# The first cross-attention tile takes the last self-attention rows from SBUF, with its statistics ahead of the rotated keys; a key group, the key rows and two weight products stand behind the first scores

**Profile.** One profiled execution on the slowest core, in us unless ns is written; L12 is line 12 of the kernel. 1 busy time (PEld: TensorE's weight loads), 2 busy tenths in 40 slices (PEclk: granted clock), 3 DMA queues, 4 the chain that ended last, 5 costly groups with the idle time before them and its releaser, 6 DMA issues.

```text
span 341.6 us, 13173 instructions
## 1 busy us (share of the span) xinstructions
PE 317.8 (93%) x5488; PEld 267.2 (78%) x5488; DVE 279.3 (82%) x583; ACT 155.4 (45%) x327; POOL 165.5 (48%) x207
## 2 busy tenths in 40 slices
PE   8989898998999989899999999999999999999971
PEld 8777677876877468888988898898998998887750
DVE  1499887786866447889999999999999998998964
ACT  1666466564654763545245235325325424524420
POOL 1353544544434064885455464554654654544520
PEclk9999999999999999999999999999999999999995
DMA  5423344445341235344123213213303303302000
GB/s 138 137 63 85 103 141 135 136 133 140 102 124 43 68 80 126 80 94 102 46 76 94 48 49 95 65 33 94 82 17 93 93 12 71 79 17 64 2 33 31
DMA packets 23161, 27.52 MB, mean 81 GB/s; under 512 B 7680, under 2 KB 17984, under 8 KB 23104
## 3 DMA queue, kind: packets, MB, share of 16 engines
q1 hardware_dynamic: 22672, 26.61, 30.1%
q10 hardware_dynamic: 432, 0.09, 0.1%
HBM read 12.53 MB, written 4.19 MB: 49 GB/s over the span
## 4 chain that ended last, share of the span: by engine, by line
PE 58%; DVE 16%; DMA 10%; issue 7%; POOL 4%; ACT 3%; SPq 2%; POOLq 0%; DVEq 0%; ACTq 0%
PE banks L1050 15%; PE banks L968 14%; PE quad L989 8%; DMA xall<-x 8%; PE quad L1021 4%; PE quad L1003 4%; PE banks L955 3%; PE quad L948 2%; DVE rs L1212 2%; DVE xh L1195 2%; POOL pn L300 1%; DVE sm L1202 1%; PE banks L780 1%; DMA q_sw<-q_sin 1%; POOL sd L293 1%
## 5 line engine op out<-in xcount | busy, mean ns | idle before, releaser
L300 POOL TENSOR_TENSOR pn<-pe,ri 128x512 f32<-128x512 f32 (+1 forms) x32 | 46.4, 1450 | 53.8 <-DVE ri L1216 53.8
L293 POOL TENSOR_TENSOR sd<-sm,mx 128x512 f32<-128x512 f32 (+1 forms) x32 | 46.4, 1452 | 53.1 <-DVE mx L1208 52.9
L1050 PE MATMUL banks<-wvo,kx 128*128 128x256 f32 x256 | 61.7, 387 | 0.1
L683 ACT ACTIVATE pt<-quad 128x512 f32<-128x512 f32 x32 | 17.5, 595 | 86.9 <-PE quad L1003 86.9
L1050 PEld LDWEIGHTS banks<-wvo,kx 128*128 128x128 f32 x256 | 46.1, 190 | 5.6 <-ACT kx L702 0.3
L610 ACT ACTIVATE kx<-banks,parity 128x256 f32<-128x256 f32 x64 | 25.1, 476 | 27.5 <-PE banks L788 27.5
L968 PE MATMUL banks<-qct,wq_latent 96*128 96x128 f32 x256 | 34.0, 276 | 0.0
L989 PE MATMUL quad<-kall,qq 64*64 64x64 f32 x2048 | 33.7, 220 | 0.3 <-issue 0.3
L1212 DVE TENSOR_REDUCE rs<-pe 128x16 f32<-128x512 f32 (+2 forms) x33 | 30.2, 914 | 3.9 <-ACT pe L591 3.9
L989 PEld LDWEIGHTS quad<-kall,qq 64*64 64x64 f32 x2048 | 31.4, 135 | 2.4 <-issue 0.6
L788 PE MATMUL banks<-xt,wqkv 128*128 128x128 f32 x256 | 32.8, 281 | 0.5 <-ACT xt L579 0.5
(11 more groups left out here) (128 smaller groups left out, 574.7 us busy)
## 6 DMA issues: line engine op xcount, KB each, us to landing
q_sw<-q_sin SPq DMA_DIRECT2D x64, 128.0 KB, 2.3
xall<-x SPq DMA_DIRECT2D x16, 128.0 KB
x_dram<-x SPq DMA_DIRECT2D x16, 128.0 KB
qq<-w_o SPq DMA_DIRECT2D x8, 256.0 KB, 3.4
xall<-x_dram SPq DMA_DIRECT2D x16, 128.0 KB, 2.4
out<-res SPq DMA_DIRECT2D x16, 128.0 KB, 2.2
kall<-kall SPq DMA_DIRECT2D x8, 128.0 KB, 2.4
wqkv<-w_qkv_t SPq DMA_DIRECT2D x3, 256.0 KB, 5.2
```

The lines of the kernel that those rows point to most:

```text
L293: eng.tensor_tensor(heads_in(sd, p, width, half), heads_in(sm, p, width, half), mx[:, p, some, None].to_broadcast([P, some.stop - some.sta ...
L300: eng.tensor_tensor(heads_in(pn, p, width, half), heads_in(pe, p, width, half), ri[:, p, some, None].to_broadcast([P, some.stop - some.sta ...
L1050: final = eng.matmul(b_y, ctxo[:, p, h, :], wvo[:, h, :], start=h == 0, stop=h == HP - 1)
```

**Timings so far.**

| what | value |
|---|---|
| time, median of 3 runs | 343.4 us (343.33 to 343.62) |
| profiled execution's own time | 343.63 us |
| its span | 341.6 us |
| busy share, TensorE | 93% |
| busy share, VectorE | 82% |
| busy share, GpSimd | 48% |
| busy share, ScalarE | 45% |
| last self result (VectorE) | starts at 111.76 us, takes 0.44 us |
| its store to DRAM, from issue to landing | 3.22 us, from 112.21 us |
| TensorE busy in 120 to 132 us | 11.40 of 12.00 us |
| TensorE busy in 132 to 149 us | 15.37 of 17.00 us |
| TensorE busy in 149 to 311 us | 161.43 of 162.00 us |

**Reference program.**

```
x = x + self_attn(layernorm(x))                   # causal over l (32), for each n, 16 heads of 16
x = x + cross_attn(layernorm(x), ctx, seg)        # below
x = x + ffn(layernorm(x))                         # RMS norm, 8-bit rows, ternary weight, bias

def cross_attn(q, kv, seg):                       # batch l (32), queries and keys over n (64)
    kv_c   = kv @ W_kvc                           # 64 latent features
    q_c    = q @ W_dq                             # 96
    q_nope, q_rope = q_c @ W_uq, rope(q_c @ W_qr)
    k_nope, v      = kv_c @ W_uk, kv_c @ W_uv     # folded into W_uq and W_o by products of weights
    k_rope = rope(kv_c @ W_kr)
    scores = (q_nope . k_nope + q_rope . k_rope) * scale     # masked to a window around seg
    return (softmax(scores) @ v) @ W_o
```

**Modification.** The last two self tiles' rows go into the first cross tile from SBUF (`take_rows`), the other 56 rows of each position are read from DRAM earlier. VectorE does the first tile's statistics ahead of `rope_keys(0)`, and tile 2's standardising behind tile 0's row maxima. The steps -2 to 0 of TensorE and ScalarE are written out (`step_begin`): key group 3 goes behind the rotary queries of tile 0, and key rows 0 and 1 and the product 9 go behind the scores of tile 0. Half of w_o moves from `qq` to `tail`, which shares its room with four buffers of the feed-forward part.

```diff
@@ -74,6 +74,11 @@
     return 8 * (t - p + 2)
 
 
+def loaded(t, p):
+
+    return nth(t, p) - 16 * (p == 0)
+
+
 def sweep(step):
...
@@ -131,7 +136,11 @@
 
 
         qq = sb("qq", [P, 2, 2, HP, P])
-        wo = qq[:, :, :, :, :].rearrange("p a c h t -> p (a c h t)").rearrange("p (h e) -> p h e", h=H)
+        tail = sb("tail", [P, 4, 2, E])
+
+        hr, hc, ffs, res = (tail[:, i, :, :] for i in range(4))
+        wo_in = [qq[:, 0, :, :, :].rearrange("p c h t -> p (c h t)").rearrange("p (g h e) -> p g h e", g=2, h=4),
+                 tail[:, :, :, :].rearrange("p i a e -> p (i a e)").rearrange("p (g h e) -> p g h e", g=2, h=4)]
 
         wq_latent = sb("wq_latent", [QC, HP, 2 * KVC])
         wq_rope = sb("wq_rope", [QC, HP, 2 * R])
...
@@ -303,9 +309,14 @@
 
 
 
-        product_kinds = [("ternary", 0), ("gamma", 0), ("keys", 0)] + [("queries", g) for g in range(4)] + [("values", g) for g in (1, 0, 3, 2)]
+        product_kinds = [("ternary", 0), ("gamma", 0), ("keys", 0)] + [("queries", g) for g in range(4)] + [("values", g) for g in (1, 0, 2, 3)]
 
         product_turns = {(NT - 1, 0): range(0, 3), (NT - 1, 1): (3, 4), (NT, 1): (5, 6)}
+        def take_rows(eng, t, p, b):
+
+            eng.wait_ge(a_x1, t + 1)
+            eng.dma_start(xall[N * b + NPT * t:N * b + NPT * t + NPT, 0, :], x1[b:P:L, p, :]).then_inc(first_in, 16)
+
         block = ctx.enter_context(nc.Block())
 
         @block.sync
...
@@ -385,7 +396,7 @@
             def load_wo(g, n):
 
                 half = slice(2 * n, 2 * n + 2)
-                eng.dma_start(wo_parts[:, g, half, :], wo_heads[g][:, half, :]).then_inc(in_wo, 16)
+                eng.dma_start(wo_in[g // 2][:, g % 2, half, :], wo_heads[g][:, half, :]).then_inc(in_wo, 16)
 
             def store_x1(t, p):
                 eng.wait_ge(a_x1, t + 1)
...
@@ -412,8 +423,20 @@
                     load_x(i + 3, 1 - p)
                 load_weights(i)
                 load_weights_late(i)
+                if i == NT:
+
+                    for q in range(2):
+                        eng.wait_ge(x1_out[q], 16 * (NT // 2 - 1))
+                    for b in range(BPT):
+                        eng.dma_start(xall[N * b:N * b + N - 2 * NPT, 0, :], x1_dram[b, 0:N - 2 * NPT, :]).then_inc(first_in, 16)
                 for t, parity_t in self_finished(i, p):
+                    if last(t):
+                        for b in range(BPT):
+                            take_rows(eng, t, parity_t, b)
                     store_x1(t, parity_t)
+                if i == NT:
+                    for b in range(BPT):
+                        take_rows(eng, NT - 2, 0, b)
 
             sweep(step_a)
...
@@ -441,8 +464,6 @@
                     eng.dma_start(q_sw[to, :, :], q_sin[half, :, :]).then_inc(q_swapped, 16)
 
             def step_b(i, p):
-                if i == -2:
-                    load_b(0, p)
                 if live(i + 3):
                     load_b(i + 3, 1 - p)
                 if i == -1:
...
@@ -450,9 +471,9 @@
                 if live(i + 1):
                     swap_halves(i + 1)
                 if i == -1:
-                    spread_rows(0)
                     spread_keys(1)
                 if i == 0:
+                    spread_rows(0)
                     spread_rows(1)
                     spread_keys(2)
                 if i == 1:
...
@@ -731,13 +752,37 @@
                 if last(i - 2):
                     x_q_t(i - 2, p)
 
+            def step_begin(i, p):
+                if i == -2:
+                    x_t(0, p, b_xt_ps, b_qc_ps, b_xt, b_t)
+                    q_c(0, p)
+                    product_out(7)
+                if i == -1:
+                    keys_out(3)
+                    product_out(8)
+                    x_t(1, p, b_xt_ps, b_qc_ps, b_xt, b_t)
+                    queries_latent_out(0, 1 - p, 0)
+                    q_c(1, p)
+                    queries_latent_out(0, 1 - p, 1)
+                if i == 0:
+                    key_rows_out(0)
+                    product_out(9)
+                    key_rows_out(1)
+                    queries_latent_out(1, 1 - p, 0)
+                    product_out(10)
+                    x_t(2, p, b_xt_ps, b_qc_ps, b_xt, b_t)
+                    queries_latent_out(1, 1 - p, 1)
+                    q_c(2, p)
+                    key_rows_out(2)
+                    exps(0, p, N, CROSS_SCALE, b_diff, b_norm, b_exp)
+
             def step_b(i, p):
+                if i <= 0:
+                    step_begin(i, p)
+                    return
                 if i >= NT - 1:
                     step_end(i, p)
                     return
-                if i == -1:
-                    key_rows_out(1)
-                    product_out(8)
                 if i == 1:
                     key_rows_out(3)
                 if live(i - 1):
...
@@ -745,10 +790,6 @@
                     p_t(i - 1, 1 - p, 1)
                 if live(i + 2):
                     x_t(i + 2, p, b_xt_ps, b_qc_ps, b_xt, b_t)
-                if i == -2:
-                    key_rows_out(0)
-                if i == 0:
-                    product_out(10)
                 if live(i + 1):
                     queries_latent_out(i + 1, 1 - p, 0)
                 if live(i - 1):
...
@@ -757,13 +798,6 @@
                     q_c(i + 2, p)
                 if live(i + 1):
                     queries_latent_out(i + 1, 1 - p, 1)
-                if i == -2:
-                    product_out(7)
-                    keys_out(3)
-                if i == -1:
-                    product_out(9)
-                if i == 0:
-                    key_rows_out(2)
                 if live(i):
                     exps(i, p, N, CROSS_SCALE, b_diff, b_norm, b_exp)
                 if live(i - 2):
...
@@ -886,7 +920,7 @@
                         eng.wait_ge(in_wo, 16 * 8)
                     for h in heads_of:
                         c = 64 * (h % 2 ^ h // 2)
-                        final = eng.matmul(dst[c:c + KVC, (h // 2) * E:(h // 2 + 1) * E], wuv_t[:, 4 * g + h, :], wo[:, 4 * g + h, :],
+                        final = eng.matmul(dst[c:c + KVC, (h // 2) * E:(h // 2 + 1) * E], wuv_t[:, 4 * g + h, :], wo_in[g // 2][:, g % 2, h, :],
                                           start=True, stop=True)
                 if heads_of[-1] == 3:
                     final.then_inc(products_ps, 1)
...
@@ -938,9 +972,8 @@
                 if last_steps:
                     make_products(i, 1)
                 if i == NT + 1:
-                    for g in range(NG):
+                    for g in range(NG - 1):
                         keys(g)
-                    key_rows(0)
 
 
             eng.wait_ge(fills, 1)
...
@@ -1095,55 +1128,64 @@
                     turn_quantised(i - 2, p)
                     feed_forward(i - 2, p)
 
+            def step_begin(i, p):
+
+                if i == -2:
+                    transpose_x(0, p, b_xh, c_x2, 0, b_t, b_xt_ps)
+                    product(7, range(2))
+                    q_c(0, p)
+                    product(7, range(2, 4))
+                if i == -1:
+                    queries(0, 1 - p, 0, (0, 1))
+                    keys(3)
+                    product(8)
+                    transpose_x(1, p, b_xh, c_x2, 0, b_t, b_xt_ps)
+                    queries(0, 1 - p, 1, (0,))
+                    q_c(1, p)
+                    queries(0, 1 - p, 1, (1,))
+                if i == 0:
+                    queries(1, 1 - p, 0, (0, 1))
+                    scores_b(0, p)
+                    key_rows(0)
+                    product(9)
+                    key_rows(1)
+                    queries(1, 1 - p, 1, (0,))
+                    product(10)
+                    transpose_x(2, p, b_xh, c_x2, 0, b_t, b_xt_ps)
+                    queries(1, 1 - p, 1, (1,))
+                    q_c(2, p)
+                    key_rows(2)
+
             def step_b(i, p):
+                if i <= 0:
+                    step_begin(i, p)
+                    return
                 if i >= NT - 1:
                     step_end(i, p)
                     return
 
-                first = i == 0
                 if live(i + 1):
                     queries(i + 1, 1 - p, 0, (0, 1))
-                if live(i) and not first:
-                    scores_b(i, p)
-                if i == -1:
-                    key_rows(1)
-                    product(8)
-                if first:
-                    scores_b(i, p)
+                scores_b(i, p)
                 if i == 1:
                     key_rows(3)
-                if live(i - 1):
-                    turn_p(i - 1, 1 - p, 0)
-                    turn_p(i - 1, 1 - p, 1)
+                turn_p(i - 1, 1 - p, 0)
+                turn_p(i - 1, 1 - p, 1)
                 if live(i + 2):
                     transpose_x(i + 2, p, b_xh, c_x2, i - 1, b_t, b_xt_ps)
-                if i == -2:
-                    product(7, range(2))
-                if first:
-                    product(10)
```

(36 more changed lines are left out.)

**Effect.** About level: a run takes 0.47% more time than it did.

The changed kernel took 344.68 us (median of 18 runs, 343.49 to 347.36) against 343.41 us before (18 runs, 342.58 to 344.79). The ratio is 1.0047, with a 95% interval of 1.0029 to 1.0065 (the two medians alone give 1.0037): slower by some 0.4 to 0.5%. Its profiled execution took 345.69 us, 343.7 us of it the span.

A forecast was written before the change was run, and what follows sets the result against it. TensorE, nearly saturated from about 120 us, was the bound. Before the first exponentials 1.46 + 0.6 - 2.2 gave about -0.1 us; later scores work and ScalarE's order moved them from 138.93 to about 139.6 us: 344.0 us, range 342.2 to 345.2.

The forecast's parts named there:

- the load gains 1.46 us at most: First cross tile's copy on ScalarE: start at 120.41 us comes forward at most about 1.46 us, not the 2.12 us reload.
- the load part without the new order would pay: First cross tile: reload of 2.12 us leaves its way; the prediction gave no separate time for this part alone.
- key group 3 turns the gain into a loss: TensorE before the first exponentials: 1.72 us of matmuls (1.88 by its row) move from its wait into the saturated stretch.
- TensorE would wait some 0.6 us for tile 1's copy: ScalarE copies group 3 and a product right ahead of tile 1's copy; TensorE waits some 0.6 us for it.
- the first scores would come about 1 us earlier: TensorE, start of the cross half: first scores placed about 1 us earlier than in the kernel before.
- one product and two groups of key rows behind the scores delay the exponentials: Between first scores and exponentials: one more product, 1.0 us, and two groups of key rows, 0.9 us.
- the exponentials, waiting on ScalarE behind the copy of key rows 2, are on the path: ScalarE: last key rows' copy stands ahead of the exponentials, with which sums, tile 1's mask and the weighing move.
- all this adds up to 0.67 us: First exponentials move from 138.93 to about 139.6 us, the weighing with them; nothing later gives that back.
- The likeliest outcome named: Whole kernel: slower by over 0.2%, chance 0.40; within 0.2% 0.33; faster by over 0.2% 0.27.

**Why the prediction was right, and what it missed.**

The prediction said 344.0 us, slower by 0.6 us, because the change moves work out of a wait of TensorE into a stretch where TensorE is saturated. The measured time was 344.68 us against 343.41 us, 1.27 us slower: the direction and the mechanism held, and a second cost was not seen.

The main cause is that the change takes key group 3's matmuls out of TensorE's wait for ScalarE's copy of the first cross tile. With these matmuls alone put back into the wait the kernel took 342.76 us, 2.15 us less than the changed kernel in the same series (344.91 us) and 1.06 us less than the kernel before (343.82 us).

This costs time in two ways. First, the work costs where it went: by the traces the first weighing of the cross half, from which on TensorE runs almost without a gap, comes 0.46 us later after the first matmul of key group 0, the end of the self half (35.14 against 34.68 us). Second, TensorE stands idle for 1.58 us in the emptied wait, and in some executions its clock falls behind it to the lower level: of four profiles with the wait empty (three of the changed kernel, one of the changed kernel with the exponentials ahead of a copy) two show it, with the first scores 1.64 and 3.27 us later. Six matmuls without use in that wait, the order otherwise the same, took the kernel from 345.05 to 343.95 us on one chip, where the kernel before took 344.02 us.

How often the clock falls can be counted by the mean granted clock of each run. In 11 of 42 runs of the changed kernel it is as low as in the two profiles with a fall (0.984 or less), in none of 36 runs of the three kernels with that wait filled (by the six matmuls, by key group 3 put back, or by TensorE's old order) and in none of the 58 runs of the kernel before whose clock is known. These 11 runs take about 2 us more than the other 31 on the average, which is some 0.55 us per run over all 42. The other 31 are still slower than the kernel before, by 1.04, 0.61 and 0.93 us in the medians of the three series, of which the order explains 0.46 us. The rest, 0.15 to 0.6 us, is within the interval of each single comparison, about 0.6 us to either side, but has the same sign in all three, and is not explained; the six matmuls gained about as much against these runs too (343.95 against 344.95 us), so not all of what they gave back is shown to be the clock.

Point by point:

- That the load gains 1.46 us at most, since ScalarE copies key group 2 until then, was exact: the first tile's copy came 8.85 us after key group 0's first matmul before and 7.39 us after the change. The saved transfer itself was not the bound: the rows lay ready 4.5 us before that copy.
- That the load part without the new order would pay follows from the same sum, and it did: alone it took 342.99 us against 343.82 us for the kernel before. The copy came 1.02 us earlier there and not 1.46 us, since it waited for TensorE's transposes behind key group 3 in its old place.
- That key group 3 turns the gain into a loss: with its matmuls back in the wait the kernel took 342.76 us, 2.15 us less than the changed kernel in the same series, 1.14 us of it by the distance from key group 0's first matmul to the first weighing. The remainder, 1.0 us, is close to the 1.10 us that the six matmuls gave back without changing that distance.
- That TensorE would wait some 0.6 us for tile 1's copy, behind the copies of key group 3: 0.51 us. That the first scores would come about 1 us earlier: 1.24 us.
- That one product and two groups of key rows behind the scores delay the exponentials: from the first scores to the exponentials it took 8.91 us against 7.21 us, 1.70 us more where 1.9 us were put down. That the exponentials, waiting on ScalarE behind the copy of key rows 2, are on the path: put ahead of that copy they shortened the way from the scores to the weighing by 0.97 us, and the kernel took 343.77 us, against 344.91 us for the changed kernel.
- That all this adds up to 0.67 us: 0.46 us. The terms were each a little off and the sum a little high. The likeliest outcome named was slower by over 0.2%, but the forecast 0.6 us is 0.17% and 0.46 us is 0.13%: that the measured time went beyond 0.2% is owed in part to a cost that was not in the sum, and in that the prediction was lucky.

The step that failed is the one that is not in the sum. It priced the emptied wait as worth nothing, because ScalarE ends it either way, and it took TensorE's speed behind the wait for granted. The profile before gave no hint of a fall: around the wait the granted clock was 1.00 throughout, and of the 2 us from 118 to 120 us TensorE was busy for 1.02 us and waited for the first tile's standardising in the rest. In a third profile of the changed kernel it was busy for 0.42 us of the same stretch, the clock fell to 0.50, the lower of its two levels (1.2 of 2.4 GHz), behind it, and sixteen matmuls of the rotary queries that take 2.05 us at the higher level took 3.37 us. The Trainium skill, page "TensorE: Matmul & The Clock Gate", Part 1, section "What's actually happening", says that the clock is set by how busy the engine has been recently. The traces and the clocks of the single runs agree in so far as no run with the wait filled shows a fall as clear as those behind the empty one. They also show that the wait alone does not decide it: a second profile of the changed kernel was busy for the same 0.42 us from 118 to 120 us and kept 1.00, and so did the first, behind the same wait of 1.58 us. The same section says of a kernel's start that the number of matmuls at the lower level varies from run to run; here it is a fall in mid-kernel that varies.

The first comparison of the two profiles also showed 0.93 us ahead of the end of the self half and 0.71 us behind the first weighing. These parts vary from one execution to the next, and no run ties them to the change: over three profiles of the changed kernel key group 0 came at 112.49, 112.05 and 111.82 us, and the stretch from the weighing to the end took 196.07, 195.91 and 195.10 us, against 111.56 and 195.36 us in the one profile of before.

**What to carry to other kernels.**

Before moving work out of a wait, see what ends that wait: if another engine ends it at the same instant either way, the work there is free, and it costs up to its full length where the engine is saturated (here 1.14 of the 1.72 us of key group 3). Take the parts of a change apart: here the load alone was worth 0.83 us, and the order that came with it cost 1.92 us (344.91 against 342.99 us). And when the times of a kernel spread more after a change than before, look at the granted clock around any wait that the change has emptied; here a few matmuls without use, or better the work that stood there, brought the time back, and no run with either had a mean clock as low as those with a fall.

**What was not expected of the hardware.**

Behind a wait of only 1.58 us TensorE's clock fell to its lower level in two of four profiles, for less than 4 us in one and more than 6 us in the other, with the first scores 1.64 and 3.27 us later, while the same wait left the clock at 1.00 in the two others. The fall did not come in the wait: in both profiles the clock was at 1.00 until TensorE had been at work again for at least 0.7 us. It lowers the mean granted clock of a span only a little (0.984 and 0.981 with it, 0.988 to 0.992 in the six profiles without), but enough to count it over many runs that were not traced; windows of 2 us around the wait show where it lies.
